# Two-layer graph network on one core: variance products in pairs, seed and scatters two steps sooner, update norm on VectorE, picks ahead of the message sum

## The chip, the cores and the metric

The kernel runs on one NeuronCore of one Trainium2 chip. The metric is the device time of one execution in microseconds (us), the median over several runs.

## The reference, cut to what matters

32 graphs of 512 nodes with 128 features pass through two layers. `adj` is sparse: about 1 entry in 16 is not zero.

```python
# layer 0
adj1 = adj + eye;  d = rsqrt(adj1.sum(2))
x = layernorm(x + (d[:, :, None] * adj1 * d[:, None, :]) @ (x @ W0) + b0)
# layer 1: a message for every pair (i, j)
m_j, m_i = x @ W1[:D], x @ W1[D:]
pre = m_j[:, None] + m_i[:, :, None] + b1            # b, i, j, o
msg = gelu(layernorm(pre) * g1 + be1)
agg = einsum('bijo,bij->bio', msg, adj)
upd = layernorm(concat([x, agg]) @ W2 + b2) * g2 + be2
out = layernorm(x + upd)
```

Only pairs with an edge count, so the kernel sorts the neighbours of each node into slots and computes the messages of these alone.

## The kernel before

**Work of one graph.** A graph is 4 tiles of 128 target nodes. A tile has 40 blocks of 128 neighbour slots in 7 units of 6, 6, 6, 6, 6, 5 and 5 blocks, so a graph is 28 units, and the program advances one unit per *step* (0 to 27 within a graph; step 27 is followed by step 0 of the next). Each engine runs `steps(cx, i)` in its own order. All waits are semaphores, and an engine works strictly in its own program order, so an instruction that waits holds everything behind it.

In step i, for unit numbers counted the same way:

- TensorE (PE): `agg` of unit i-4 (L1262, messages times `spread`); then `prepare` (the next graph's work) and `sort` (the next tile's); then `z` of unit i (L1296 and L1300: `mi_g` gathered by the one-hot `pick`, into one of two PSUM buffers). `z` of unit i waits for VectorE's sum of unit i-2 (`c_z`) and for the picks of unit i (`c_pick`).
- ScalarE (ACT): gelu of unit i-3 (L646); `r_sb` and `tmp` of unit i-1 (L657, L661: the neighbour's half of the message, scaled); then `prepare` and `sort`.
- VectorE (DVE): the sum of unit i-2 (L993 or L996: `msg = z + tmp`, after ACT's `tmp`); the picks of unit i+1 (L1022, L1017); the spreads of unit i-2 (L1054, L1050). Between these stand five slots, `others(0)` to `others(4)`, for small work of `prepare`, `sort`, `finish` and the statistics: slot 0 right after the sum, slot 1 after the first pick, slot 2 after all picks.
- GpSimd (POOL): powers for the norms, edge masks, and the scatters of sorted neighbour rows to DRAM (L460). SyncE (SP) loads them back.

**`prepare` of the next graph** runs 8 steps ahead: its step s is the program's step s - 8 (s = 15 is step 7). The numbers `S_...` (L57 to L60) say at which s each piece is done, and `F_...` number the fills of the one PSUM bank `p_ps` that most of its products share, in their order: a product waits until ACT or DVE has emptied the fill before. The pieces here:

- variance products `S_V` (L1183), 4 blocks of 128x512 through `p_ps`, emptied by ACT into `var` (L584) with the bias `norm_j`; `norm_j` comes from products with `sqj` (`S_NRM`, L1172, L572).
- `S_SEED`: ACT changes its function table, takes the reciprocal root of all `var` at once (L590), and changes the table back at the next gelu (L646). Then, per block jt: ACT squares (`half`, L595, s = `S_SEED` + jt), DVE multiplies (L877, slot 0 of s = `S_ROOT` + jt), ACT squares again (L598, same s), DVE writes `stage` (L880, slot 0 of s = `S_ROOT` + jt + 1), POOL scatters (s = `S_SCATTER` + jt).
- `mj_g` and `mi_g` (`S_MJ`, `S_MI`), and the overflow count (`S_OVER`, `S_OVERS`).

**`sort` of the next tile** repeats every 7 steps on the PSUM bank `t_ps`: edges (L1195), roots (L1201), ranks (L1205, emptied by ACT into `rank` at L609), transposed ranks (L1209), heavy rows (L1214). The first pick of a tile waits for its `rank`. With the numbers here `rank` of the next tile is made in steps 5, 12, 19 and 26, and the picks of its first unit in steps 6, 13, 20 and 27.

**`finish`** normalises the graph before: in step 9 ACT makes `res` (L625, 4 instructions) after DVE's `shift2` (L900).

A tile whose nodes have too many neighbours goes through `overflow`, in which PE, DVE and ACT wait for one another; this input has 7 such rounds.

## Time and profile before

| | us |
|---|---|
| median of 3 runs | 3912.49 (3911.11 to 3913.35) |
| the profiled execution: time | 3909.49 |
| its span, first to last instruction | 3907.7 |
| busy in the span: PE, ACT, DVE, POOL | 3529.1, 3459.9, 3161.0, 1620.8 |
| DMA queues' share of 16 engines | 15.0% hardware, 7.0% software |
| mean granted TensorE clock | 0.981 of full speed |
| chain that ended last | PE 63%, ACT 19%, DVE 8%, issue 7%, POOL 2% |

Three engines are busy for 81 to 90% of the span, so no single one explains it; the shares are means over steps with different limits, and what a change is worth has to be read from the steps that it touches.

### The profile page before, as it was taken

What the parts mean: (1) busy time and instruction counts of PE and PEld (TensorE: products, weight loads), DVE (VectorE), ACT (ScalarE), POOL (GpSimd) and SP (SyncE); (2) the same over time, 40 slices, a digit from 0 to 9 for tenths busy, and PEclk for the clock granted to TensorE, in tenths of its full rate; (3) what the DMA queues carried; (4) which work ended last, traced back from release to release, by engine and by line L of the source; (5) the groups of instructions that cost most, each with busy time, mean ns of one, the idle gap of its engine ahead of it and who ended that gap; (6) DMA issues with size and microseconds to landing.
All of it is one profiled execution on the core that took longest, in us unless ns stands there. A gap on an engine that the chain in (4) does not pass through costs nothing.

```text
span 3907.7 us, 93731 instructions
## 1 busy us (share of the span) xinstructions
PE 3529.1 (90%) x29118; PEld 3210.3 (82%) x29119; DVE 3161.0 (81%) x7117; ACT 3459.9 (89%) x9481; POOL 1620.8 (41%) x1206
## 2 busy tenths in 40 slices
...
GB/s 35 84 85 78 86 45 70 74 88 86 80 35 64 88 78 61 58 68 88 81 85 51 54 82 88 79 83 48 67 77 88 85 82 53 65 68 88 74 66 15
DMA packets 305534, 276.55 MB, mean 71 GB/s; under 512 B 16688, under 2 KB 263984, under 8 KB 304944
## 3 DMA queue, kind: packets, MB, share of 16 engines
q1 hardware_dynamic: 272176, 168.59, 15.0%
...
## 4 chain that ended last, share of the span: by engine, by line
PE 63%; ACT 19%; DVE 8%; issue 7%; POOL 2%; DVEq 1%; DMA 0%; ACTq 0%; SPq 0%; POOLq 0%; PEldq 0%
PE agg_even_ps L1262 11%; PE z_even_ps L1300 10%; PE z_odd_ps L1300 9%; PE agg_odd_ps L1262 8%; ACT tmp L661 6%; PE p_ps L1183 3%; PE p_ps L1116 3%; ACT msg L646 3%; PE z_even_ps L1296 3%; PE z_odd_ps L1296 2%; DVE msg L996 2%; ACT root L590 2%; DVE pick L1022 1%; DVE spread L1054 1%; POOL table L460 1%
## 5 line engine op out<-in xcount | busy, mean ns | idle before, releaser
L661 ACT ACTIVATE tmp<-nbr,r_sb 128x128 f32<-128x128 f32 x4864 | 1519.6, 389 | 29.2
L1022 DVE SCALAR_TENSOR_TENSOR pick<-rank,root_p 128x512 f32<-128x512 bf16 (+3 forms) x1664 | 935.9, 591 | 16.4 <-ACT rank L609 16.4
L1054 DVE SCALAR_TENSOR_TENSOR spread<-rankT,nbr 128x512 f32<-128x512 bf16 (+3 forms) x1664 | 905.2, 572 | 0.0
L460 POOL DMA_INDIRECT table<-stage,row_id x512 | 720.0, 1406 | 363.2 <-issue 326.7
L646 ACT ACTIVATE msg<-msg 128x768 f32<-128x768 f32 (+1 forms) x896 | 727.0, 811 | 35.5 <-issue 18.6
L1262 PE MATMUL agg_odd_ps<-spread,msg 128*128 128x128 f32 x5120 | 652.2, 277 | 37.7 <-issue 23.2
L1300 PEld LDWEIGHTS z_odd_ps<-mi_g,pick 128*128 128x128 f32 x5120 | 626.5, 192 | 30.1 <-issue 0.5
L1300 PEld LDWEIGHTS z_even_ps<-mi_g,pick 128*128 128x128 f32 x5120 | 625.5, 192 | 30.2 <-issue 0.7
L1262 PEld LDWEIGHTS agg_odd_ps<-spread,msg 128*128 128x128 f32 x5120 | 610.0, 193 | 46.5 <-issue 27.9
L1300 PE MATMUL z_odd_ps<-mi_g,pick 128*128 128x129 f32 x5120 | 646.8, 276 | 0.0
L1300 PE MATMUL z_even_ps<-mi_g,pick 128*128 128x129 f32 x5120 | 645.7, 275 | 0.0
L1262 PE MATMUL agg_even_ps<-spread,msg 128*128 128x128 f32 x5120 | 645.2, 275 | 0.0
L1262 PEld LDWEIGHTS agg_even_ps<-spread,msg 128*128 128x128 f32 x5120 | 608.4, 192 | 0.0
L996 DVE TENSOR_TENSOR msg<-z_odd_ps,tmp 128x768 f32<-128x768 f32 x320 | 305.1, 953 | 313.9 <-ACT tmp L661 313.0
L466 POOL TENSOR_TENSOR rank_heavy<-rank,behind 128x256 bf16<-128x256 bf16 x128 | 114.5, 895 | 852.9 <-ACT rank L609 852.2
L996 DVE TENSOR_TENSOR msg<-z_even_ps,tmp 128x768 f32<-128x768 f32 x320 | 305.1, 953 | 77.3 <-ACT tmp L661 76.4
L426 POOL TENSOR_SCALAR edge<-adj_g 128x512 bf16<-128x512 f32 x128 | 261.0, 2065 | 40.4 <-ACT edge L530 40.4
L1296 PE MATMUL z_even_ps<-be_split,ones_b 128*128 128x387 bf16 (+1 forms) x896 | 215.1, 322 | 45.2 <-DVE msg L996 42.6
L993 DVE TENSOR_TENSOR msg<-z_even_ps,tmp 128x384 f32<-128x384 f32 (+1 forms) x256 | 112.4, 480 | 141.4 <-ACT tmp L661 124.6
L1296 PE MATMUL z_odd_ps<-be_split,ones_b 128*128 128x387 bf16 (+1 forms) x896 | 215.2, 322 | 8.6 <-DVE msg L996 8.4
L477 POOL TENSOR_TENSOR res<-res,vecs 128x512 f32<-128x512 f32 x32 | 54.7, 1710 | 353.7 <-ACT res L625 353.7
L405 POOL TENSOR_TENSOR y_y<-y_v,minus_half 128x4 f32<-128x4 f32 x32 | 55.0, 1720 | 265.2 <-DVE y_v L820 265.2
...
## 6 DMA issues: line engine op xcount, KB each, us to landing
...
nbr_root<-table SPq DMA_DIRECT2D x128, 256.0 KB, 4.0
nbr_heavy<-table SPq DMA_DIRECT2D x128, 128.0 KB
...
table<-stage,row_id POOLq DMA_INDIRECT x512
...
```

What stands on the lines that cost most here:

```text
L426: last = pool.tensor_scalar(edge[:, it, :], adj_g[:, it, :], 0.0, 0.0, ALU.is_equal, ALU.is_equal)
L460: pool.indirect_dma_start(table[q], bass.IndirectOffsetOnAxis(ap=row_id[:, jt * TB + it:jt * TB + it + 1], axis=0), stage[:, jt, it, :], N ...
L646: act.activation(msg[:, c % MSGS, 0:size, :], msg[:, c % MSGS, 0:size, :], ACT.Gelu).then_inc(c_msg, 1)
L661: last = act.activation(tmp[:, c % 2, n - FROM[u], :], half_row, ACT.Identity, scale=r_sb[:, c % 2, n - FROM[u]:n - FROM[u] + 1])
L996: last = dve.tensor_tensor(msg[:, c % MSGS, :, :].rearrange("p (h k) d -> p h k d", h=2), z_cols[c % 2][:, :, :, 0:D], tmp[:, c % 2, :, :] ...
L1022: ins = dve.scalar_tensor_tensor(into.rearrange("p k n -> p (k n)"), rank[:, it, span], float(MARK + t), root_p[:, it, span], ALU.is_equal ...
L1054: ins = dve.scalar_tensor_tensor(into, rankT[:, it, jt:jt + count, :], float(MARK + t), nbr[:, it, jt:jt + count, 0:P], ALU.is_equal, ALU. ...
L1116: last = mm(dst, stage[:, mt, it, 0:P], sup[:, mt, :], start=(mt == 0), stop=(mt == TB - 1))
L1183: mm(p, mjT[:, jt * P:(jt + 1) * P], miT[:, :], start=True, stop=True).then_inc(p_fill, 1)
L1262: last = mm(agg_ps[it % 2][:, 0, 0:P], msg[:, c % MSGS, n - FROM[u], :], spread[:, n % RING, :], start=(n == 0), stop=True, skip_group_che ...
L1296: mm(z[:, h, 0:some, :].rearrange("p k w -> p (k w)"), ones_b[:, :], be_split[:, 0:some, :].rearrange("p k w -> p (k w)"), start=True, sto ...
L1300: last = mm(z[:, w // 3, w % 3, :], pick[:, n % RING, :], mi_g[:, q, it, :], start=False, stop=True, skip_group_check=True)
```

## The change

1. The four variance products are made two in one step (s = 15, 15, 16, 16), alternately in `p_ps` and in `agg_ps[1]`, which is idle in these steps. The `norm_j` products move to the bank `t_ps` and stand behind the products of s = 15 on PE; ACT's `norm_j` also waits for the heavy rows' product in that bank.
2. `S_SEED` goes from 19 to 17, `S_ROOT` from 21 to 19, `S_SCATTER` from 22 to 20; `S_MJ` from 19 to 17, `S_MI` from 20 to 21, `S_OVER` from 21 to 18, `S_OVERS` from 26 to 20.
3. `res` is made by DVE (4 `tensor_scalar`, slot 2 of step 9) and no longer by ACT; `shift2` goes.
4. DVE's step begins with the picks of unit i+1; `others(0)` comes after the first of them, and the sum of unit i-2 after all of them, followed by `others(1)` and `others(2)`.

```diff
-S_V = (15, 16, 17, 18)
-S_HB, S_MJ, S_MI, S_SEED, S_ROOT, S_SCATTER, S_OVER, S_OVERS = 18, 19, 20, 19, 21, 22, 21, 26
+S_V = (15, 15, 16, 16)
+S_HB, S_MJ, S_MI, S_SEED, S_ROOT, S_SCATTER, S_OVER, S_OVERS = 18, 17, 21, 17, 19, 20, 18, 20
...
+        v_banks = (p_ps, agg_ps[1], p_ps, agg_ps[1])
...
                 if s == S_NRM:
                     act.wait_ge(p_norm, a + 1)
-                    act.activation(norm_j[:, :], agg_ps[1][:, 0, NORM:NORM + TB], ACT.Identity, scale=1.0 / D).then_inc(p_normed, 1)
+                    if not is_int(a, 1):
+                        act.wait_ge(t_fill, (a * TB - (TB - 1)) * NR + (R_HEAVY + 1))
+                    act.activation(norm_j[:, :], t_ps[:, 0, NORM:NORM + TB], ACT.Identity, scale=1.0 / D).then_inc(p_normed, 1)
...
-                if s == Z_RUN + 2:
-                    act.wait_ge(e_shift2, e + 1)
...
-                        last = act.activation(res[:, it, :], u_sb[:, it, :], ACT.Identity,
-                                              bias=shift2[:, it:it + 1], scale=z_y[:, it:it + 1])
...
                 if (s, slot) == (Z_RUN + 2, 2):
                     dve.wait_ge(z_seq, (e + 1) * POWS)
-                    dve.scalar_tensor_tensor(shift2[:, :], mv2[:, :, 0], -1.0, z_y[:, :], ALU.mult, ALU.mult).then_inc(e_shift2, 1)
...
+                        last = dve.tensor_scalar(res[:, it, :], u_sb[:, it, :], mv2[:, it, 0:1], z_y[:, it:it + 1], ALU.subtract, ALU.mult)
...
-                c = i - 2
-                if cx.known(c) and c < PC:
-                    size = SIZES[where(c)[2]]
-                    dve.wait_ge(c_tmp, g + (c + 1))
...
-                others(0)
                 made = 0
                 for c in ((0, 1) if cx.first and i == 0 else (i + 1,)):
...
                         if made == 1:
-                            others(1)
+                            others(0)
...
+                c = i - 2
+                if cx.known(c) and c < PC:
+                    size = SIZES[where(c)[2]]
+                    dve.wait_ge(c_tmp, g + (c + 1))
...
+                others(1)
                 others(2)
...
+                for jt in range(TB):
+                    if s == S_V[jt]:
+                        pe.wait_ge(p_ev, a * NF + max(F_V[0], F_V[jt] - 1))
+                        mm(v_banks[jt][:, 0, :], mjT[:, jt * P:(jt + 1) * P], miT[:, :], start=True, stop=True, skip_group_check=True).then_inc(p_fill, 1)
                 if s == S_NRM:
-                    pe.wait_ge(p_ev, a * NF + (F_MJT + 1))
                     if not is_int(a, 1):
-                        pe.wait_ge(p_normed, a)
+                        pe.wait_ge(t_ev, (a * TB - (TB - 1)) * NR + (R_RANKT + 1))
```

**DVE, step 13 and the start of step 14, in the loop over pairs of graphs.** Line numbers are each kernel's own; before, L996 and L993 are sums, L1022 picks, L1054 spreads, L877 and L880 the seed's products. Before:

```order
L996 TENSOR_TENSOR msg<-z_odd_ps,tmp 128x768
L877 SCALAR_TENSOR_TENSOR half<-var,half 128x512
L1022 SCALAR_TENSOR_TENSOR pick<-rank,root_p 128x512
L904 BN_STATS stats<-res 128x6
L1022 SCALAR_TENSOR_TENSOR pick<-rank,root_p 128x512
L907 BN_AGGR mv<-stats 128x2
L1054 SCALAR_TENSOR_TENSOR spread<-rankT,nbr 128x512
L971 BN_AGGR mv<-stats 128x2
L904 BN_STATS stats<-res 128x6
L1054 SCALAR_TENSOR_TENSOR spread<-rankT,nbr 128x512
L907 BN_AGGR mv<-stats 128x2
L993 TENSOR_TENSOR msg<-z_even_ps,tmp 128x384
```

The same step of the changed kernel (L1004 picks, L875 `stage`, L872 `half`, L1025 the sum, L1053 spreads):

```order
L1004 SCALAR_TENSOR_TENSOR pick<-rank,root_p 128x512
L875 SCALAR_TENSOR_TENSOR stage<-half,root 128x4x128
L872 SCALAR_TENSOR_TENSOR half<-var,half 128x512
L1004 SCALAR_TENSOR_TENSOR pick<-rank,root_p 128x512
L1025 TENSOR_TENSOR msg<-z_odd_ps,tmp 128x768
L903 BN_STATS stats<-res 128x6
L906 BN_AGGR mv<-stats 128x2
L1053 SCALAR_TENSOR_TENSOR spread<-rankT,nbr 128x512
L970 BN_AGGR mv<-stats 128x2
L903 BN_STATS stats<-res 128x6
L1053 SCALAR_TENSOR_TENSOR spread<-rankT,nbr 128x512
L906 BN_AGGR mv<-stats 128x2
```

The sum that opened the step now stands fifth, behind two picks and two products of the seed.

**PE, steps 7 and 8, in the first pair of graphs.** L1183 is a variance product, L1172 the `norm_j` products, L1214 the heavy rows; L1296 and L1300 are z, L1262 agg. Before:

```order
L1262 MATMUL agg_even_ps<-spread,msg 128x128 x6
L1172 MATMUL agg_odd_ps<-ones,sqj 128x1 x4
L1183 MATMUL p_ps<-miT,mjT 128x512
L1214 MATMUL t_ps<-lower,edge_heavy 128x128
L1296 MATMUL z_odd_ps<-be_split,ones_b 128x387 x2
L1300 MATMUL z_odd_ps<-mi_g,pick 128x129 x6
L1262 MATMUL agg_even_ps<-spread,msg 128x128 x6
L1183 MATMUL p_ps<-miT,mjT 128x512
```

The changed kernel (L1261 agg, L1170 variance, L1175 `norm_j`, L1213 heavy, L1295 and L1299 z):

```order
L1261 MATMUL agg_even_ps<-spread,msg 128x128 x6
L1170 MATMUL p_ps<-miT,mjT 128x512
L1170 MATMUL agg_odd_ps<-miT,mjT 128x512
L1175 MATMUL t_ps<-ones,sqj 128x1 x4
L1213 MATMUL t_ps<-lower,edge_heavy 128x128
L1295 MATMUL z_odd_ps<-be_split,ones_b 128x387 x2
L1299 MATMUL z_odd_ps<-mi_g,pick 128x129 x6
L1261 MATMUL agg_even_ps<-spread,msg 128x128 x6
L1170 MATMUL p_ps<-miT,mjT 128x512
L1170 MATMUL agg_odd_ps<-miT,mjT 128x512
```

Two variance products stand in each of the two steps, and the `norm_j` products have gone behind the first two.

## Rows read from the trace of the kernel before

**Rows 1.** Windows, one graph: stretch, then busy us of PE, PEld, DVE, ACT, POOL, clock.

```profile
2643.40:2758.20 114.80, 106.91 (x896) 97.47 (x893) 95.17 (x211) 105.95 (x292) 50.31 (x37) 1.00 0.24 75
2683.90:2699.50 15.60, 13.39 (x117) 12.25 (x116) 9.71 (x19) 14.87 (x31) 4.92 (x7) 1.00 0.01 2
2703.53:2719.41 15.88, 13.78 (x114) 12.61 (x114) 15.67 (x32) 15.55 (x47) 10.49 (x9) 1.00 0.27 100
```

**Rows 2.** Timeline of ACT, same graph, steps 7 to 13: start, us, instruction, [idle before].

```profile
2671.19 0.15 ACT L572 ACTIVATE norm_j<-agg_odd_ps 128x4 f32<-128x4 f32 x1
2672.02 0.69 ACT L584 ACTIVATE var<-p_ps,norm_j 128x512 f32<-128x512 f32 x1 [0.68 <-PE p_ps L1183]
...
2677.53 0.16 ACT L657 COPY r_sb<-z_even_ps 128x6 f32<-128x6 f32 x1 [0.28 <-PE z_even_ps L1300]
...
2679.50 1.64 ACT L625 ACTIVATE res<-u_sb,shift,z_y 128x128 f32<-128x128 f32 x4
...
2688.59 0.58 ACT L569 COPY mj_g<-p_ps 128x512 f32<-128x512 f32 x1 [0.58 <-PE p_ps L1163]
...
2697.63 0.56 ACT L578 COPY mi_g<-p_ps 128x512 f32<-128x512 f32 x1
2698.10 0.63 ACT L595 ACTIVATE half<-root 128x512 f32<-128x512 f32 x1
2698.63 0.57 ACT L609 CAST rank<-t_ps 128x512 bf16<-128x512 f32 x1
...
2701.50 0.71 ACT L598 ACTIVATE half<-half,cube_col 128x512 f32<-128x512 f32 x1
```

**Rows 3.** Timeline of DVE, same graph, steps 13 and 14.

```profile
2697.76 0.96 DVE L996 TENSOR_TENSOR msg<-z_odd_ps,tmp 128x768 f32<-128x768 f32 x1 [4.99 <-ACT tmp L661]
2698.63 0.68 DVE L877 SCALAR_TENSOR_TENSOR half<-var,half 128x512 f32<-128x512 f32 x1
2699.23 0.69 DVE L1022 SCALAR_TENSOR_TENSOR pick<-rank,root_p 128x512 f32<-128x512 bf16 x1
2699.84 0.29 DVE L904 BATCH_NORM_STATS2 stats<-res 128x6 f32<-128x128 f32 x1
2700.04 0.90 DVE L1022 SCALAR_TENSOR_TENSOR pick<-rank,root_p 128x512 f32<-128x512 bf16 x1
...
2702.49 0.85 DVE L993 TENSOR_TENSOR msg<-z_even_ps,tmp 128x384 f32<-128x384 f32 x2
```

**Rows 4.** Timeline of PE, same graph, steps 8 and 14 to 18.

```profile
2674.81 1.02 PE L1183 MATMUL p_ps<-miT,mjT 128*128 128x512 f32 x2
2675.67 0.49 PE L1296 MATMUL z_even_ps<-be_split,ones_b 128*128 128x387 bf16 x2
...
2703.53 0.50 PE L1296 MATMUL z_even_ps<-be_split,ones_b 128*128 128x387 bf16 x2
...
2706.60 0.50 PE L1296 MATMUL z_odd_ps<-be_split,ones_b 128*128 128x387 bf16 x2
...
2710.84 0.50 PE L1296 MATMUL z_even_ps<-be_split,ones_b 128*128 128x387 bf16 x2 [1.29 <-DVE msg L996]
...
2719.41 0.49 PE L1296 MATMUL z_even_ps<-be_split,ones_b 128*128 128x387 bf16 x2
```

**Rows 5.** Timeline, all engines, same graph, step 27.

```profile
2751.87 0.95 DVE L996 TENSOR_TENSOR msg<-z_odd_ps,tmp 128x768 f32<-128x768 f32 x1
2751.93 0.56 ACT L609 CAST rank<-t_ps 128x512 bf16<-128x512 f32 x1
```

**Rows 6.** Timeline of DVE behind a round of overflow: next sum, next two picks.

```profile
2158.90 0.96 DVE L996 TENSOR_TENSOR msg<-z_even_ps,tmp 128x768 f32<-128x768 f32 x1 [0.29 <-DVE o_slotT L941]
2159.77 1.28 DVE L1022 SCALAR_TENSOR_TENSOR pick<-rank,root_p 128x512 f32<-128x512 bf16 x2
```

**Rows 7.** Timeline of PE, start-up: a variance product with nothing beside it.

```profile
84.97 2.08 PE L1183 MATMUL p_ps<-miT,mjT 128*128 128x512 f32 x2 [0.78 <-ACT var L584]
```

**Rows 8.** Window around an overflow round, columns as in Rows 1.

```profile
2153.00:2157.00 4.00, 2.21 (x11) 1.92 (x12) 0.82 (x4) 1.95 (x5) 1.89 (x2) 0.57 0.20 57
```

More of the change, by code:

```diff
@@ L234, in adj_resnorm_kernel @@
             sem(f"c_{n}") for n in ("pick", "spread", "zp", "r", "tmp", "z", "msg", "agg"))
-        (e_agg, e_aggc, e_u, e_uc, e_st2, e_shift2, e_upd, e_scaled, e_res, e_st3, e_shift3, e_out, e_store) = (
-            sem(f"e_{n}") for n in ("agg", "aggc", "u", "uc", "st2", "shift2", "upd", "scaled", "res", "st3", "shift3",
+        (e_agg, e_aggc, e_u, e_uc, e_st2, e_upd, e_scaled, e_res, e_st3, e_shift3, e_out, e_store) = (
+            sem(f"e_{n}") for n in ("agg", "aggc", "u", "uc", "st2", "upd", "scaled", "res", "st3", "shift3",
                                     "out", "store"))
@@ L583, in prepare @@
                             act.wait_ge(p_new, a * TB - (TB - jt - 1))
-                        act.activation(var[:, jt, :], p, ACT.Relu, bias=norm_j[:, jt:jt + 1], scale=2.0 / D).then_inc(p_ev, 1)
+                        act.activation(var[:, jt, :], v_banks[jt][:, 0, :], ACT.Relu, bias=norm_j[:, jt:jt + 1], scale=2.0 / D).then_inc(p_ev, 1)
                 if s == S_SEED:
@@ L619, in finish @@
             def finish(e, q, s):
-                if s == Z_RUN + 2:
-                    act.wait_ge(e_shift2, e + 1)
-                    if not is_int(e, 1):
-                        act.wait_ge(e_out, e)
-                    for it in range(TB):
-                        last = act.activation(res[:, it, :], u_sb[:, it, :], ACT.Identity,
-                                              bias=shift2[:, it:it + 1], scale=z_y[:, it:it + 1])
-                    last.then_inc(e_upd, 1)
                 if s == GC - AHEAD + S_X + 3:
@@ L899, in finish @@
                     dve.wait_ge(z_seq, (e + 1) * POWS)
-                    dve.scalar_tensor_tensor(shift2[:, :], mv2[:, :, 0], -1.0, z_y[:, :], ALU.mult, ALU.mult).then_inc(e_shift2, 1)
+                    if not is_int(e, 1):
+                        dve.wait_ge(e_out, e)
+                    for it in range(TB):
+                        last = dve.tensor_scalar(res[:, it, :], u_sb[:, it, :], mv2[:, it, 0:1], z_y[:, it:it + 1], ALU.subtract, ALU.mult)
+                    last.then_inc(e_upd, 1)
                 for it in range(TB):
```

37 lines of the change are left out of this document (16 added, 21 removed).

## Prediction

> **What bounds the kernel now.** I read four views: windows over one graph without overflow, then the timelines of ACT, DVE and PE inside it, from step 7 to step 18. The graph takes 114.80 us, of which PE is busy 106.91, ACT 105.95 and DVE 95.17 [rows 1]. PE is thus the bound over most of the graph and idles 7.9 us of it. The idling lies around the seed: from 2683.90 to 2699.50 PE has 13.39 of 15.60 us and ACT 14.87, with DVE at only 9.71; from z(14) at 2703.53 to z(18) at 2719.41 PE has 13.78 of 15.88, while DVE has 15.67 and ACT 15.55 [rows 1]. So in the first stretch ACT holds the others up (DVE waits 4.99 us for ACT's `tmp` before the sum of unit 11 [rows 3]), and in the second DVE does: z(16) waits 1.29 us for a sum [rows 4]. What the change is worth is decided in these eight steps, and the quantity to follow is when z(18) can start, since behind it PE is the bound again and a time won or lost stays.
>
> **ACT up to the rank.** The first pick of the tile that starts at unit 14 needs `rank`, whose eviction by ACT ends at 2698.63 + 0.57 = 2699.20 [rows 2]. I count ACT's work from `norm_j` (2671.19) to there.
> - `norm_j` starts later: the `norm_j` products now follow two variance products instead of going ahead of one. A variance product holds PE for 2675.67 - 2674.81 = 0.86 us [rows 4]; two of them, less the little that the heavy rows cost, put `norm_j` some 1.65 later.
> - Work that leaves the stretch: `res`, which takes about 1.54 of its 1.64 us when the next instruction overlaps it, and `mi_g`, 2698.10 - 2697.63 = 0.47. Waits that should go, since ACT then never catches up with PE: 0.68, 0.28 and 0.58, together 1.54 [rows 2].
> - Work that enters: with `S_SEED` and `S_ROOT` two steps sooner, two more first squares (0.53 each, 2698.63 - 2698.10) and two second squares (0.61 each, of a row of 0.71) now stand ahead of the rank: 2.28 [rows 2].
> - Sum: +1.65 - 1.54 - 0.47 - 1.54 + 2.28 = +0.4. The rank ends near 2699.5, where it was. If one of the waits stays, it is up to 0.6 later; if `norm_j` is not late, 1.6 sooner.
>
> So ACT's relief (1.54 us per graph) is not felt in this stretch: it is spent on squares that now come ahead of the rank.
>
> **DVE in steps 13 and 14, the term that decides.** Before, the sum of unit 11 opened step 13 at 2697.76, before the rank was there [rows 3]. Now it is fifth, behind a pick that cannot start before the rank. Spacings from row to row are 0.60 for a pick, a `half` or a `stage`, 0.87 for a six-block sum and 0.77 for a five-block sum [rows 3]. From 2699.5: pick 0.60, `stage` 0.60, `half` 0.60, pick 0.60, sum 0.87, which ends at 2702.8; z(13) needs this sum, which before had ended by 2697.76 + 0.87 = 2698.6 [rows 3]. Then statistics and spreads, 0.20 (2700.04 - 2699.84) and 1.62 (2702.49 - 2700.87), one pick, `stage` and `half`, 1.80, and the sum of unit 12, 0.77: it ends at 2707.1. z(14) needs this sum, and it began at 2703.53 [rows 4]. **z(14) is 3.6 us later.** Counted in the same way, the sums of units 13 to 16 end near 2710.1, 2712.9, 2716.2 and 2718.9, since `stage` and `half` are through two steps sooner; z(15) to z(18), at 3.3 us a step, are not held up by them.
>
> From z(14) to z(18) PE then works without waiting. Its busy time of 13.78 [rows 1] is the upper bound; it counts ends that are modelled and stretch where PE waits. The lower bound is four steps like the one from z(14) to z(15), which has no sort work in it: 4 x (2706.60 - 2703.53) = 12.3 [rows 4]. Edges and roots stand in two of the four, so I take 13.3, nearer to the upper end. z(18) then starts at 2720.4 in place of 2719.41: +1.0, **of which I take +0.9**, since later waits in the graph can absorb a little. Bounds: -0.4 (12.3, and a rank 0.4 sooner) and +1.7 (13.78, and 0.2 later). Of 32 graphs 31 prepare a successor: 31 x 0.9 = +28, from -12 to +53.
>
> **The other tiles.** At steps 6, 20 and 27 the first pick waits for a rank as well. At step 27 the sum starts at 2751.87 and the rank ends at 2751.93 + 0.56 = 2752.49, 0.62 later [rows 5]; the sum now waits this long and two picks more. Part of it reaches PE: +0.2 per graph, from 0 to 0.6, so +6 (0 to 19). At 6 and 20 the sums run well ahead of z, and I take nothing.
>
> **Overflow.** After each of the 7 rounds all engines start together, and DVE's first act was the sum at 2158.90 with two picks of 1.28 after it [rows 6]. Now the picks go first: about 1.0 each time, +7 (0 to 9).
>
> **Edits that I cost at nothing.** `res` on DVE: four operations of 128x128, which lie between the 0.20 of the statistics and the 0.90 of a long pick [rows 3], so 0.8 to 3.6 us per graph; they stand in step 9, to which the seed's table load and root now move, with the 5.9 us in which DVE had nothing to do (15.60 - 9.71 [rows 1]). If that cover were gone, at most 1.2 per graph would reach z. The scatters, four indirect DMAs from POOL two steps sooner, are read back only in the next graph; POOL is busy 50.31 of 114.80 us [rows 1], so what they pass in its queue is not late, and SP's loads behind them start no earlier. `S_MJ`, `S_MI` and `S_OVER` move products of under 1.5 us into steps where PE waits anyway (`S_MI` stands ahead of z(13), which now waits). At the start of the run nothing lies beside the preparation: a variance product took 2.08 us and waited 0.78 for ACT [rows 7]. Pairs in two banks save the waits but put `norm_j` behind: -1, from -3 to +0.6. The last graph's `res` is off ACT: -1.
>
> **Sum.** 28 + 6 + 7 - 1 - 1 = +39 on the profiled execution's 3909.5, so 3948.5; the median of the runs is 3.0 above that execution, which gives **3951**. With all bounds, 3897 to 3993.
>
> **Rivals.**
> Faster: *DVE uses its idle time and never binds.* For it speaks that DVE waits 4.99 us ahead of the sum [rows 3], time in which picks could be made, and that it was full from z(14) to z(18) [rows 1]. If z(14) is no later than now, PE runs 13.3 from 2703.5 and z(18) starts at 2716.8, 2.6 sooner: 31 x 2.6 = 81, with the ends of the run about 85 less: 3828. It decides this way if the rank ends before about 2696, or if ACT turns out to be 2 us or more sooner; a part of that gives 3830 to 3900. Against it: in step 13 the pick has to wait for the rank, by the count above. Chance 0.24.
> No change: *the change does not move z(18).* The rank comes 1 us sooner than counted, the sums are late by 2.1, and this only takes the place of the 2.1 us in which PE waits between z(14) and z(18) now (15.88 - 13.78 [rows 1]). 3905 to 3920, chance 0.14.
> Much slower: *the clock drops in the new waits.* Around overflow rounds, where PE waits for other engines, the granted clock is 0.57 over 4 us [rows 8], the lower of its two levels (1.2 against 2.4 GHz). PE's waits before z(13) and z(14) grow by over 3 us in all. If each graph lost what the 4 us window lost, 0.43 x 4 = 1.7 us, that is 53: 4004. Against it: with waits of up to 1.29 in a graph the clock is 1.00 in every window of it [rows 1]. Chance 0.08.
> The Trainium skill ("TensorE: Matmul & The Clock Gate", Part 1) calls the throttled state the default, which activity lifts. By that rule a graph whose idling is gathered into two long waits is worse off than one with the same idling in many short ones; the trace agrees in the overflow rounds, and does not show it in any graph without them.
>
> **How the numbers follow.** The forecast has 0.54, the rivals 0.24, 0.14 and 0.08. A measurement of this kernel tells some 0.2% from no change, about 8 us. Faster is 0.24, same 0.14, slower 0.62 (forecast and clock). The forecast's own range is 3897 to 3993. To hold 8 in 10 the range goes down into the upper part of the faster rival, to 3870, and up to 3990: left out are half of that rival, 0.12, and the clock rival, 0.08.
>
> **What would show it.** Right: DVE waits for ACT's rank before the first pick at steps 13 and 27; z(13) and z(14) wait for sums by 2 us or so, and z(16) no longer does; from z(14) to z(18) PE takes 12.3 to 13.8; ACT's busy time falls by some 48 us (31 x 1.54) and DVE's rises by 25 or more; a graph takes near 115.7 instead of 114.8. Wrong: z(14) starts without a wait for DVE, or the rank ends 2 us or more sooner against z(8), or the granted clock falls below 1.00 in a graph without overflow.

## The result and the profile after

The changed kernel takes 3971.18 us (median of 4 runs, 3968.94 to 3973.85) against 3911.8 in the same session: ratio 1.0148, 95% interval 1.0136 to 1.016. It is slower, as forecast, by 59 us where 39 were forecast, and the time lies inside the forecast's range (3870 to 3990).

The profile's page of the changed kernel, its span, busy times and three of its costliest groups (busy us, mean ns, then idle before, with what ended most of it):

```profile
span 3972.1 us, 93699 instructions
...
PE 3538.3 (89%) x29118; PEld 3232.2 (81%) x29119; DVE 3114.4 (78%) x7213; ACT 3428.0 (86%) x9353; POOL 1535.9 (39%) x1206
...
L1004 DVE SCALAR_TENSOR_TENSOR pick<-rank,root_p 128x512 f32<-128x512 bf16 (+3 forms) x1664 | 905.2, 570 | 352.1 <-ACT rank L612 321.3
...
L1025 DVE TENSOR_TENSOR msg<-z_odd_ps,tmp 128x768 f32<-128x768 f32 x320 | 304.2, 951 | 217.8 <-ACT tmp L656 217.4
...
L1295 PE MATMUL z_even_ps<-be_split,ones_b 128*128 128x387 bf16 (+1 forms) x896 | 217.7, 325 | 115.9 <-DVE msg L1025 63.5
```

The same group of picks in the kernel before:

```profile
L1022 DVE SCALAR_TENSOR_TENSOR pick<-rank,root_p 128x512 f32<-128x512 bf16 (+3 forms) x1664 | 935.9, 591 | 16.4 <-ACT rank L609 16.4
```

ACT is busy 32 us less than before although the run is longer. DVE now idles 321 us in front of picks, waiting for `rank`, where it idled 16 us; its waits for `tmp` in front of sums fell from 517 us to 242. How long DVE idles does not say what a wait costs: in a graph without overflow it waits some 10 us for ranks, but only 0.7 of them in step 13. The others lie in steps 6, 20 and 27 (2.5, 2.3 and 4.5 us), and there a z is at most 0.5 us later for it. The waits that count are those of z for sums, 51 us in all before and 153 us in the changed kernel.

To see where a graph loses, I set the start of each z of the two kernels side by side, counted from the graph's own z(0). The table gives how much later each z starts than in the kernel before (us, medians over ten graphs without overflow that are the first of their pair, the first and last pair left out; "end" is the next graph's z(0)). The later columns belong to the experiments.

| | changed | sum first | with filler | step 11 | picks first alone | slot 0 behind | tiles | both |
|---|---|---|---|---|---|---|---|---|
| z(8) | 1.63 | 1.63 | 1.63 | 1.63 | 0.00 | 1.63 | 1.63 | 1.66 |
| z(10) | 1.17 | 1.17 | 1.27 | 1.24 | 0.00 | 1.22 | 1.20 | 1.25 |
| z(11) | 2.41 | 3.37 | 3.37 | 2.41 | 0.00 | 3.37 | 2.41 | 3.41 |
| z(12) | 3.20 | 1.51 | 1.51 | 1.48 | 0.00 | 1.51 | 3.20 | 1.55 |
| z(13) | 3.43 | 0.30 | 0.30 | 0.20 | 2.99 | 2.17 | 2.06 | 0.24 |
| z(14) | 4.09 | 1.25 | 1.24 | 1.04 | 3.66 | 3.03 | 2.90 | 1.42 |
| z(15) | 4.04 | 2.75 | 1.37 | 1.18 | 3.81 | 3.52 | 3.01 | 2.96 |
| z(18) | 1.73 | 0.49 | -0.34 | -0.53 | 3.24 | 1.81 | 0.75 | 0.65 |
| end | 1.90 | 0.50 | -0.26 | -0.49 | 4.20 | 2.11 | 0.96 | 0.94 |

The column of the changed kernel has the forecast's shape: z(14) about 4 us late, more than half of it made good by z(18), the rest kept. Single graphs scatter about these medians: the ends of the ten lie 1.2 to 3.2 us late in the changed kernel. The second graphs of a pair end 2.18 late in the median: they are 0.48 late already after steps 0 to 2.

The timeline of DVE in the changed kernel, steps 12 to 14 of the graph of [rows 3] (a second graph of its pair, z(8) at 2714.85, so its clock stands 39.18 ahead of that of [rows 3]):

```profile
2731.69 0.69 DVE L875 SCALAR_TENSOR_TENSOR stage<-half,root 128x512 f32<-128x512 f32 x1 [1.34 <-ACT half L601]
2732.30 0.68 DVE L872 SCALAR_TENSOR_TENSOR half<-var,half 128x512 f32<-128x512 f32 x1
2732.90 0.49 DVE L1004 SCALAR_TENSOR_TENSOR pick<-rank,root_p 128x128 f32<-128x128 bf16 x2
2733.30 0.42 DVE L999 SCALAR_TENSOR_TENSOR pick<-rank_heavy,root_p 128x256 f32<-128x256 bf16 x1
2733.64 0.95 DVE L1025 TENSOR_TENSOR msg<-z_even_ps,tmp 128x768 f32<-128x768 f32 x1
...
2736.96 0.69 DVE L1004 SCALAR_TENSOR_TENSOR pick<-rank,root_p 128x512 f32<-128x512 bf16 x1 [0.73 <-ACT rank L612]
2737.57 0.75 DVE L875 SCALAR_TENSOR_TENSOR stage<-half,root 128x512 f32<-128x512 f32 x1
2738.24 0.68 DVE L872 SCALAR_TENSOR_TENSOR half<-var,half 128x512 f32<-128x512 f32 x1
2738.84 0.74 DVE L1004 SCALAR_TENSOR_TENSOR pick<-rank,root_p 128x512 f32<-128x512 bf16 x1
2739.51 0.94 DVE L1025 TENSOR_TENSOR msg<-z_odd_ps,tmp 128x768 f32<-128x768 f32 x1
...
2744.02 0.87 DVE L1022 TENSOR_TENSOR msg<-z_even_ps,tmp 128x384 f32<-128x384 f32 x2
```

Two waits of DVE are to be seen, each with a sum behind it. In step 13 the first pick waits for the rank, and the sum of unit 11 starts at 2739.51. In step 12, `stage` in slot 0 waits 1.34 us for ACT's second square, with the sum of unit 10 behind it. What ACT had done by then (its timeline, same graph):

```profile
2718.73 0.59 ACT L570 COPY mj_g<-p_ps 128x512 f32<-128x512 f32 x1
2719.33 1.28 ACT L593 ACT_TABLE_LOAD   x1
2720.62 2.00 ACT L593 ACTIVATE root<-var,eps_col 128x2048 f32<-128x2048 f32 x1
...
2729.02 1.86 ACT L656 ACTIVATE tmp<-nbr,r_sb 128x128 f32<-128x128 f32 x6
2730.79 0.24 ACT L672 COPY u_sb<-agg_even_ps 128x128 f32<-128x128 f32 x1
2730.93 0.72 ACT L601 ACTIVATE half<-half,cube_col 128x512 f32<-128x512 f32 x1
...
2733.47 1.86 ACT L656 ACTIVATE tmp<-nbr,r_sb 128x128 f32<-128x128 f32 x6
2735.23 0.71 ACT L601 ACTIVATE half<-half,cube_col 128x512 f32<-128x512 f32 x1
2735.84 0.61 ACT L598 ACTIVATE half<-root 128x512 f32<-128x512 f32 x1
2736.36 0.56 ACT L612 CAST rank<-t_ps 128x512 bf16<-128x512 f32 x1
```

The `tmp` of unit 10 was through at 2730.8, that of unit 11 at 2735.3; their sums started 2.8 and 4.2 us later. The rank ends at 2736.92, 22.1 after z(8); before it was 23.5 after z(8) [rows 2, 4], and z(8) is now 2.1 later in this graph, 0.5 of it from steps 0 to 2. Without these 0.5 the rank comes 0.2 later in the graph than it did, so it is at nearly the same place. TensorE's timeline there, the z's and one wait in each:

```profile
2734.64 0.45 PE L1295 MATMUL z_even_ps<-be_split,ones_b 128*128 128x387 bf16 x2 [1.55 <-DVE msg L1025]
...
2740.51 0.44 PE L1295 MATMUL z_odd_ps<-be_split,ones_b 128*128 128x387 bf16 x2
...
2744.95 0.50 PE L1295 MATMUL z_even_ps<-be_split,ones_b 128*128 128x387 bf16 x2 [1.48 <-DVE msg L1022]
...
2758.57 0.49 PE L1295 MATMUL z_even_ps<-be_split,ones_b 128*128 128x387 bf16 x2
```

z(12) and z(14) wait for sums. Most graphs show such a wait before z(13) too (1.3 to 1.5 us); in this one no wait is named there, but z(13) starts at 2740.51, just as the sum of unit 11 ends (2739.51 + 0.94). From z(14) to z(18) TensorE needs 13.62 us with no wait for a sum named, where before it took 15.88 [rows 1, 4].

### The profile page after: what moved, and what is told of

Read it like the earlier page. It is cut to its first block, busy times and chain, and to the rows that moved or that the text cites. A ratio compares the mean times of both kernels' runs of the same rounds, so it can differ in the third digit from the quotient of the medians.

```text
span 3972.1 us, 93699 instructions
## 1 busy us (share of the span) xinstructions
PE 3538.3 (89%) x29118; PEld 3232.2 (81%) x29119; DVE 3114.4 (78%) x7213; ACT 3428.0 (86%) x9353; POOL 1535.9 (39%) x1206
## 3 DMA queue, kind: packets, MB, share of 16 engines
q14 instruction: 295, 2.41, 0.2%
## 4 chain that ended last, share of the span: by engine, by line
PE 56%; ACT 20%; DVE 11%; issue 10%; POOL 1%; ACTq 1%; DVEq 1%; DMA 0%; SPq 0%; POOLq 0%; PEldq 0%
PE z_even_ps L1299 11%; PE agg_even_ps L1261 9%; PE agg_odd_ps L1261 9%; PE z_odd_ps L1299 8%; ACT tmp L656 7%; PE z_even_ps L1295 3%; ACT msg L641 3%; DVE msg L1025 2%; PE z_odd_ps L1295 2%; DVE pick L1004 2%; ACT root L593 2%; PE p_ps L1115 2%; PE p_ps L1102 1%; DVE msg L1022 1%; DVE spread L1053 1%
## 5 line engine op out<-in xcount | busy, mean ns | idle before, releaser
L1004 DVE SCALAR_TENSOR_TENSOR pick<-rank,root_p 128x512 f32<-128x512 bf16 (+3 forms) x1664 | 905.2, 570 | 352.1 <-ACT rank L612 321.3
L1053 DVE SCALAR_TENSOR_TENSOR spread<-rankT,nbr 128x512 f32<-128x512 bf16 (+3 forms) x1664 | 868.1, 549 | 0.0
L461 POOL DMA_INDIRECT table<-stage,row_id x512 | 659.6, 1288 | 386.9 <-issue 376.6
L1261 PE MATMUL agg_odd_ps<-spread,msg 128*128 128x128 f32 x5120 | 664.2, 280 | 62.9 <-ACT msg L641 37.0
L1261 PEld LDWEIGHTS agg_odd_ps<-spread,msg 128*128 128x128 f32 x5120 | 622.7, 196 | 71.7 <-ACT msg L641 43.4
L1299 PEld LDWEIGHTS z_even_ps<-mi_g,pick 128*128 128x128 f32 x5120 | 635.7, 195 | 30.9 <-issue 1.7
L1299 PE MATMUL z_even_ps<-mi_g,pick 128*128 128x129 f32 x5120 | 656.3, 278 | 0.0
L1299 PEld LDWEIGHTS z_odd_ps<-mi_g,pick 128*128 128x128 f32 x5120 | 625.3, 192 | 30.0 <-issue 0.3
L1261 PE MATMUL agg_even_ps<-spread,msg 128*128 128x128 f32 x5120 | 647.1, 276 | 0.0
L1299 PE MATMUL z_odd_ps<-mi_g,pick 128*128 128x129 f32 x5120 | 646.0, 275 | 0.0
L1261 PEld LDWEIGHTS agg_even_ps<-spread,msg 128*128 128x128 f32 x5120 | 610.2, 193 | 0.0
L1025 DVE TENSOR_TENSOR msg<-z_odd_ps,tmp 128x768 f32<-128x768 f32 x320 | 304.2, 951 | 217.8 <-ACT tmp L656 217.4
L467 POOL TENSOR_TENSOR rank_heavy<-rank,behind 128x256 bf16<-128x256 bf16 x128 | 127.9, 1000 | 794.1 <-ACT rank L612 793.4
L1295 PE MATMUL z_even_ps<-be_split,ones_b 128*128 128x387 bf16 (+1 forms) x896 | 217.7, 325 | 115.9 <-DVE msg L1025 63.5
L1025 DVE TENSOR_TENSOR msg<-z_even_ps,tmp 128x768 f32<-128x768 f32 x320 | 302.5, 945 | 2.1 <-ACT tmp L656 2.1
L435 POOL COPY stage<-mj_g 128x512 f32<-128x512 f32 x128 | 105.2, 863 | 410.7 <-ACT mj_g L570 410.7
L1295 PE MATMUL z_odd_ps<-be_split,ones_b 128*128 128x387 bf16 (+1 forms) x896 | 214.3, 321 | 40.4 <-DVE msg L1025 37.6
L1295 PEld LDWEIGHTS z_even_ps<-be_split,ones_b 128*128 128x128 bf16 x896 | 74.0, 98 | 171.5 <-DVE msg L1025 73.1
L652 ACT COPY r_sb<-z_odd_ps 128x6 f32<-128x6 f32 x448 | 71.6, 160 | 83.9 <-PE z_odd_ps L1299 77.0
```

Source lines behind the costliest of these rows:

```text
L435: last = pool.tensor_copy(stage[:, jt, :, P:2 * P], mj_g[:, jt, :].unsqueeze(1).to_broadcast([P, TB, D]))
L461: pool.indirect_dma_start(table[q], bass.IndirectOffsetOnAxis(ap=row_id[:, jt * TB + it:jt * TB + it + 1], axis=0), stage[:, jt, it, :], N ...
L467: pool.tensor_tensor(rank_heavy[:, at(k), :, :], rank[:, at(k), 0:HEAVY_W].unsqueeze(1).to_broadcast([P, HEAVY_TILES * HEAVY_T, HEAVY_W]), ...
L1004: ins = dve.scalar_tensor_tensor(into.rearrange("p k n -> p (k n)"), rank[:, it, span], float(MARK + t), root_p[:, it, span], ALU.is_equal ...
L1025: last = dve.tensor_tensor(msg[:, c % MSGS, :, :].rearrange("p (h k) d -> p h k d", h=2), z_cols[c % 2][:, :, :, 0:D], tmp[:, c % 2, :, :] ...
L1053: ins = dve.scalar_tensor_tensor(into, rankT[:, it, jt:jt + count, :], float(MARK + t), nbr[:, it, jt:jt + count, 0:P], ALU.is_equal, ALU. ...
```

## The experiments

Two theories stood against each other. ORDER: the loss comes from sums that now stand behind picks, the rank and slot 0. BURST: it comes from ScalarE's table loads, root and squares, moved into steps 9 to 12.

**The sum first again** (VectorE's order as before, all else as changed):

```diff
+                c = i - 2
...
+                others(0)
                 made = 0
                 for c in ((0, 1) if cx.first and i == 0 else (i + 1,)):
...
-                            others(0)
+                            others(1)
...
-                others(1)
                 others(2)
```

> The change with VectorE's order put back: the sum of unit i-2 opens the step, then slot 0, the picks, and slots 1 and 2; pairs, seed, scatters and update norm stay as changed. Theory ORDER (the loss comes from sums that stand behind picks, the rank and the seed's products): the sum of unit 11 follows its tmp at once, z(14) is no more than 1 us later than in the kernel before, and with half and stage out of VectorE's way two steps sooner z(18) comes 1 to 2.5 us sooner: 3840 to 3890 us, faster than the kernel before. Rival BURST (the loss comes from the seed's table loads, root and squares, now in steps 9 to 12 where z had no reserve): z(11) stays 2.4 us later and most of the loss stays: 3940 to 3970 us.

Measured: 3901.68 us, ratio 0.9967 (0.9956 to 0.9978). The order alone accounts for some 70 us, more than the whole loss: ORDER holds. The 3840 to 3890 that I expected did not come. The sum of unit 11 now starts before the rank is there. In this run's graph with z(8) at 2319.49 the rank ends 22.1 after it, at 2341.6:

```profile
2340.98 0.94 DVE L995 TENSOR_TENSOR msg<-z_odd_ps,tmp 128x768 f32<-128x768 f32 x1
...
2343.04 0.67 DVE L1021 SCALAR_TENSOR_TENSOR pick<-rank,root_p 128x512 f32<-128x512 bf16 x1
```

The table shows that z(14) is 1.25 late in place of 4.09. It shows as well that z(11) is even later (3.37, made good in part by z(12) and nearly all by z(13)), and that between z(14) and z(15) 1.5 us are lost again.

**The new order alone**, on the kernel before: item 4 of the change and nothing else.

```diff
-                            others(1)
+                            others(0)
...
+                c = i - 2
...
+                others(1)
                 others(2)
```

> The kernel before with nothing but VectorE's new order (picks and slot 0 ahead of the sum). Theory ORDER: the sum of unit 11 waits for the rank at 2699.2 of the old trace and for three operations of 0.6 us, z(14) is 2.5 us later, and since VectorE has half and stage until step 17, z(18) is 1.5 to 2.5 us later: 3960 to 3990 us. Rival BURST: within 10 us of the kernel before.

Measured: 4049.68 us, ratio 1.0347 (1.033 to 1.0365). The direction is ORDER's, the size twice what was expected. DVE waits 8.57 us in step 13 of a graph, and the sum stands behind the pick:

```profile
1935.14 0.69 DVE L1005 SCALAR_TENSOR_TENSOR pick<-rank,root_p 128x512 f32<-128x512 bf16 x1 [8.57 <-ACT rank L609]
1935.75 1.10 DVE L877 SCALAR_TENSOR_TENSOR half<-var,half 128x512 f32<-128x512 f32 x1
...
1937.37 0.95 DVE L1026 TENSOR_TENSOR msg<-z_odd_ps,tmp 128x768 f32<-128x768 f32 x1
```

Here z(14) is 3.66 late and z(18) still 3.24: without the seed's shift VectorE keeps `half` and `stage` to step 17, and hardly anything is made good. Another 1.0 us is lost behind z(18), mostly in steps 22 and 23; why was not traced. And the granted clock falls in step 13 of all 31 graphs, to 0.50 to 0.69. Windows of this kernel, columns as in [rows 1], the 13.4 us up to a z(13) and the step behind it:

```profile
1925.00:1938.40 13.40, 8.14 (x71) 7.23 (x71) 4.83 (x9) 13.24 (x26) 3.86 (x5) 1.00 0.00 1
1938.40:1942.80 4.40, 4.40 (x26) 4.18 (x27) 4.40 (x14) 2.93 (x9) 0.00 (x0) 0.62 0.02 4
```

TensorE was busy 8.14 of 13.40 us at a granted clock of 1.00; then it was busy for all of 4.40 us at a mean of 0.62, in part at the lower of its two levels. It is the prediction's clock rival, in another kernel.

**Slot 0 behind the sum; the sum first at tile starts; both.** Picks stay ahead of the sum. The first edit moves `others(0)` behind the sum. The second puts the sum first in steps 6, 13, 20 and 27, so that no sum waits for a rank:

```diff
-                            others(0)
...
+                others(0)
                 others(1)
                 others(2)
```

```diff
+                if (i + 1) % UNITS == 0:
...
+                else:
```

> The change with the picks still ahead of the sum, but all small work of slot 0 (half, stage, edge products and others) behind the sum. Tells the share of the slot work from that of the rank. If the slot work is what delays the sums (1.2 us a step in steps 12 to 15), 1.0 to 1.5 us of each graph come back: 3920 to 3945 us. If the wait for the rank alone decides, under 0.4 us a graph: 3955 to 3971 us.

> The change with the sum first in the steps whose picks belong to a new tile (6, 13, 20, 27), so that no sum waits for a rank; in the other 24 steps picks and slot 0 go first. If the wait for the rank decides, 1.0 to 1.9 us of each graph come back, and the odd graphs lose the wait at step 27 too: 3905 to 3940 us. If the slot work decides, VectorE's queue is as long behind the rank as ahead of it and under 0.6 us a graph comes back: 3950 to 3971 us.

> The change with both parts of VectorE's delay taken out at once: in steps 6, 13, 20 and 27 the sum goes first, in the others only the picks stand ahead of the sum and slot 0 behind it. If rank and slot work hide each other (each edit alone brought back 0 and 1 us a graph), the two together bring back most of the 2.2 us: 3895 to 3925 us. If picks ahead of a sum cost by themselves, it stays above 3935 us. If picks ahead pay where no rank is waited for, it is below the run with the sum first, under 3895 us.

Measured: 3978.06 us (ratio 1.0158, 1.0141 to 1.0175), 3941.12 (1.0067, 1.0042 to 1.0091) and, both together, 3926.52 (1.0045, 1.0029 to 1.0061). The first alone brings nothing, the second 30 us, both 45. The table says why: with slot 0 behind the sum z(12) is 1.7 us sooner (1.51 late for 3.20), but z(13) then waits for the sum behind the rank (2.17 late), and the clock falls behind z(13) or z(14) in 20 of 31 graphs. With the sum first at the tile start, z(12) is still 3.20 late, and z(14) comes 1.2 sooner. The two waits lie one behind the other, and what is gained at one is waited out at the other. Either of my two accounts by itself ("the rank decides", "the slot work decides") falls. Against the run with the sum first, the run with both, in which picks still lead in 24 of 28 steps, takes 25 us more (each graph ends 0.4 to 0.8 us later). The clock falls behind z(14) in 18 graphs there against 15, so a part of the 25 may be the clock's; the two were not taken apart. Picks ahead in all these steps did not pay, though none of them needs a rank.

**The rank sooner on ScalarE.** In the changed kernel the rank is emptied right after the gelu, ahead of `r_sb`, `tmp` and the squares.

```diff
+                k_sort, t_sort = cx.sorted(i)
+                if k_sort is not None and t_sort == T_RANK:
+                    sort(cx.tiles + k_sort, k_sort, t_sort)
                 c = i - 1
...
-                if k is not None:
+                if k is not None and t != T_RANK:
```

> The change, with ScalarE emptying the rank right after its gelu, ahead of r_sb, tmp and the seed's squares, in the steps that make a rank (5, 12, 19, 26); VectorE still makes picks first. The rank then ends some 3 us sooner in step 12 and tmp 0.5 us later. Theory ORDER with the rank as the releaser: VectorE's picks of step 13 start 1 to 3 us sooner, z(13) and z(14) come 1 to 2.5 us sooner, and 1 to 2 us of each graph come back: 3905 to 3940 us. Rival (VectorE's amount of work in steps 12 to 14, or the seed on ScalarE, decides and the rank only stands at its end): under 0.5 us a graph, 3955 to 3975 us.

Measured: 4043.2 us, ratio 1.0329 (1.0312 to 1.0346): a miss. From z(8) to z(14) the graph does get 1.2 us shorter than in the changed kernel (1.26 lost for 2.46), with the rank 19.0 us after z(8) for 22.1. But in steps 5, 19 and 26 ScalarE now reaches the rank before TensorE has it and holds back its own `tmp`: `tmp` starts 2 to 4 us after the end of its z there, where 0.2 to 0.5 was usual. A graph ends 4.2 us late for 1.9 (second graphs of a pair 4.6 for 2.2), although 1.2 was gained at z(14), so some 3.3 us are lost in the other tiles. The rank was one of the releasers at step 13, worth about 1.2 us of the 2.5 that are lost between z(8) and z(14).

**The parts by themselves.** Update norm alone (item 3), pairs alone (item 1), and both without shift and order, on the kernel before:

```diff
-                        last = act.activation(res[:, it, :], u_sb[:, it, :], ACT.Identity,
-                                              bias=shift2[:, it:it + 1], scale=z_y[:, it:it + 1])
...
+                        last = dve.tensor_scalar(res[:, it, :], u_sb[:, it, :], mv2[:, it, 0:1], z_y[:, it:it + 1], ALU.subtract, ALU.mult)
```

```diff
-S_V = (15, 16, 17, 18)
+S_V = (15, 15, 16, 16)
...
+        v_banks = (p_ps, agg_ps[1], p_ps, agg_ps[1])
```

> The kernel before with only the update norm moved: VectorE makes res in step 9 by four tensor_scalar, ScalarE does not. ScalarE's chain up to the rank and to the tmp of unit 11 is 1.5 us shorter, VectorE was idle there. If ScalarE's seed stretch is what z(12) to z(14) wait for, 0.5 to 1.5 us of each graph go: 3865 to 3897 us. If VectorE binds right behind it from z(14) to z(18): under 0.3 us a graph, 3903 to 3913 us.

> The kernel before with only the variance products in pairs and two banks (norm_j behind the first two), seed and scatters where they were. The start of the run gets 4 to 6 us shorter (two of four rounds of 2.86 us between product and eviction go, norm_j is about 1 us later). In the loop the seed still begins at step 11, so z moves by less than 0.3 us a graph either way: 3897 to 3917 us.

> Pairs and the update norm on VectorE, with the kernel before's order on VectorE and the seed, scatters, mj_g, mi_g and the overflow count at their old steps: the change without its shift of two steps and without its new order. Against the run with the sum first (3901.7 us), which has the shift, it tells what the shift does. If the seed's burst in steps 9 to 12 costs what the relief brings (the even graphs fall to the lower clock at z(14)), this one is faster: 3860 to 3895 us. If the shift helps or does nothing: 3900 to 3915 us.

Measured: 3914.22 us (0.9999, 0.9989 to 1.0008), 3907.98 (0.9986, 0.9976 to 0.9995) and 3908.31 (0.9984, 0.9975 to 0.9994). The update norm does nothing: ScalarE is busy 35 us less (3424.8 for 3459.9), 1.1 us a graph, and this does not move z(14) by 0.02 us. Pairs alone leave the loop where it was (z(8) 1.63 late, z(10) already 0.05 early) and save 4.2 us before the first z. Against them the run with the sum first (0.9967) has the shift of the seed, which is thus worth about 6 us by the medians (the intervals of the ratios only just part). I had expected 24 to 74 us from that run against the kernel before.

**Does the clock take the shift's gain?** In the run with the sum first the step z(14) takes 3.2 us at clock 1.00 in 16 graphs and 4.6 at 0.63 or 0.64 in 15. Windows of that kernel, the two steps ahead of such a z(14) and its own:

```profile
2337.60:2346.90 9.30, 7.50 (x65) 6.82 (x65) 9.30 (x27) 9.20 (x25) 6.11 (x2) 1.00 0.06 22
2346.90:2351.60 4.70, 4.64 (x26) 4.58 (x27) 4.70 (x12) 4.48 (x15) 4.12 (x2) 0.64 0.24 87
```

I filled TensorE's waits in step 14 with products whose results nobody reads:

```diff
+                if s == S_MI + 1:
+                    pe.wait_ge(p_ev, a * NF + NF)
+                    mm(p, mjT[:, 0:P], miT[:, :], start=True, stop=True)
...
+                    for _ in range(8 if at(k) == 2 else 0):
+                        mm(p[:, 0:P], edge_heavy[:, :, :].rearrange("p k w -> p (k w)"), lower[:, :], start=True, stop=True)
```

> The run with the sum first, plus TensorE work that computes nothing new in step 14, where TensorE waits 0.81 us for the transposed rank and 1.05 us for the sum of unit 12: one more variance product (0.86 us) into the idle bank p_ps and the heavy rows' product eight more times (some 0.5 us). In that run 15 of 31 graphs show a granted clock of 0.63 to 0.82 from z(14) to z(15) and lose 1.4 us there, 0.9 us of it to the end. Theory CLOCK (the wait lets the clock fall, and that costs the even graphs): the clock stays at 1.00, the even graphs get as short against the kernel before as the odd ones, 15 x 0.9 = 13 us: 3883 to 3893 us. Rival (the drop is hidden behind VectorE or ScalarE): 3897 to 3908 us.

Measured: 3894.02 us, ratio 0.9956 (0.9941 to 0.997). The same place in a graph of that kernel, TensorE's timeline and the windows of steps 13 and 14:

```profile
2568.28 1.02 PE L1179 MATMUL p_ps<-miT,mjT 128*128 128x512 f32 x2
2569.24 0.62 PE L1217 MATMUL t_ps<-lower,edge_heavy 128*128 128x128 bf16 x8
...
2570.53 0.50 PE L1300 MATMUL z_even_ps<-be_split,ones_b 128*128 128x387 bf16 x2 [0.62 <-DVE msg L992]
```

```profile
2565.50:2570.53 5.03, 4.41 (x38) 3.39 (x36) 5.03 (x14) 4.97 (x14) 4.64 (x2) 1.00 0.12 42
2570.53:2573.72 3.19, 3.18 (x26) 2.92 (x27) 3.19 (x9) 2.96 (x10) 2.66 (x2) 1.00 0.19 72
```

The clock is 1.00 from z(14) to z(15) in all 31 graphs, the step takes 3.2 in all, and z(18) is 0.34 early where it was 0.49 late. In the trace the theory holds: the graphs together are 10.6 us shorter and the start 1.9, of 12.1 us between the profiled spans (3896.3 and 3884.2). The medians differ by 7.7 us, and the intervals of the two ratios overlap, so the size is the trace's. The graphs that had lost were not the even ones, as I had put it: of the 15, six are second graphs of a pair. The Trainium skill ("TensorE: Matmul & The Clock Gate", Part 1) calls the throttled state the default, which activity lifts; the trace agrees, with 0.63 behind the wait and 1.00 where the wait was filled.

**The seed one step sooner** instead of two, with the sum first:

```diff
-S_HB, S_MJ, S_MI, S_SEED, S_ROOT, S_SCATTER, S_OVER, S_OVERS = 18, 17, 21, 17, 19, 20, 18, 20
+S_HB, S_MJ, S_MI, S_SEED, S_ROOT, S_SCATTER, S_OVER, S_OVERS = 18, 17, 21, 18, 20, 21, 18, 20
```

> The run with the sum first, with the seed, its products and scatters one step sooner than in the kernel before instead of two (18, 20, 21). If the place of ScalarE's seed stretch sets z(11) to z(14), the waits move one step and the time lies between 3895 and 3912 us; if one step sooner avoids the fall of the clock at z(14), the even graphs lose 0.9 us less: 3885 to 3895 us.

Measured: 3990.15 us, ratio 1.0207 (1.0187 to 1.0228): a miss by 80 us, and not where I looked. Counted from z(0), z(18) is on time in the first graphs of a pair and 0.7 early in the second, but the step from z(23) to z(24) takes 6.7 us where the kernel before takes 4.17. There (DVE and POOL timelines of that kernel):

```profile
2425.82 3.23 DVE L1021 SCALAR_TENSOR_TENSOR pick<-rank,root_p 128x256 f32<-128x256 bf16 x2
...
2429.66 1.69 DVE L1053 SCALAR_TENSOR_TENSOR spread<-rankT,nbr 128x512 f32<-128x512 bf16 x2
```

```profile
2426.46 1.28 POOL L411 TENSOR_TENSOR pre_g<-x_g,vecs 128x512 f32<-128x512 f32 x1
2427.70 8.32 POOL L427 TENSOR_SCALAR edge<-adj_g 128x512 bf16<-128x512 f32 x4
```

POOL reaches `pre_g` 59.8 us after z(8), where it was at 52.9 in the run with the sum first, and it and `edge` now fall on VectorE's picks of step 23, two of which take 3.23 us. The start of `pre_g` alone does not tell the kernels apart: in the kernel before it starts 58.8 after z(8) and that step is not long. But there VectorE waits for a `tmp` until 59.9, and its two picks, which take 0.42 and 0.69 us, start only at 60.9, when `pre_g` is through (60.1). In this run the pick of 128x256 that runs beside `pre_g` takes 2.22 us (2.2 in 27 of 32 graphs) and one of 128x512 takes 1.09; in the run of the next experiment a pick of 128x512 beside `pre_g` takes 1.68 for 0.68. So these two picks beside `pre_g` took 5 and 2.5 times as long. That this makes the step long is still an argument and not shown: no edit moved `pre_g` alone.

**Picks ahead in one step only**, on top of the filler: in step 11, where VectorE waits 4.7 us and no rank is needed.

```diff
+                if i % GC == 11:
...
+                else:
```

> The run with the filler (3894.0 us), with picks and slot 0 ahead of the sum in step 11 alone, where VectorE waits 4.7 us for the tmp of unit 9 and the picks wait for no rank; in the other 27 steps the sum is first. Theory ORDER (picks ahead pay where VectorE is idle and cost where they wait for a rank or hold up a sum whose tmp is there): about 1.6 us of VectorE's work moves into the idle time, z(11) comes 1 us and z(14) 1 to 1.6 us sooner, and z(18) 0.8 to 1.5 us: 3845 to 3875 us. Rival (ScalarE's tmp binds as soon as VectorE does not): under 0.3 us a graph, 3884 to 3897 us.

Measured: 3890.27 us, ratio 0.9944 (0.993 to 0.9958), the fastest median of all (its interval overlaps that of the run with the filler, on which it stands), but short of the 3845 to 3875 expected. z(11) comes 0.96 sooner, as expected; z(12) to z(18) only 0.03 to 0.2. The sum of unit 10, which waited for nothing in the run with the filler, now waits 1.36 us for its `tmp`; the later sums wait for none and start 0.2 sooner. So the rival ("`tmp` binds as soon as VectorE does not") holds for the one sum at which the gain is lost.

## Why the prediction was right

- **What bounds, and where to look**: right. z(10) is 1.17 late, z(14) 4.09 and z(18) 1.73, and behind z(18) the loss stays. Putting back VectorE's order takes z(18) to 0.49 late in the first graphs of a pair and 0.35 early in the second.
- **ACT up to the rank, +0.4, end near 2699.5**: right. The rank ends 22.07 after z(8), which is 1.63 late: 2675.67 + 1.63 + 22.07 = 2699.37 (2699.20 before, so +0.2). The terms came too: `norm_j` is 1.60 later (1.65 forecast), and 0.33 is left of the 1.54 of waits that should go. That ScalarE's relief buys nothing was right as well (update norm alone: 0.9999).
- **DVE in steps 13 and 14, z(13) at 2702.8, z(14) at 2707.1, 3.6 late**: right: z(14) was 3.9 to 4.1 late. Put on the old trace's clock like the rank, the sums of units 11 to 16 end at 2702.8, 2707.3, 2710.2, 2712.9, 2716.2 and 2718.8, where 2702.8, 2707.1, 2710.1, 2712.9, 2716.2 and 2718.9 were forecast. One wait was missing: `stage` in slot 0 of step 12 waits 1.34 us for ScalarE's square, so z(12) was 3.2 late already. It hid behind the wait for the rank; that the numbers at z(13) fit in spite of it is luck.
- **From z(14) to z(18), 13.3 us, +1.0, taken as +0.9**: the term that was mis-sized. z(18) is 1.73 late in the first graphs of a pair, at the upper bound of +1.7. Of the 0.8 that it is more than +0.9, about 0.5 comes from z(14) (4.09 for 3.6), 0.3 from here (TensorE took 13.62) and 0.1 from later waits, which absorbed nothing. In 31 graphs this is about 26 us. The busy time of the old trace (13.78), called an upper bound, was nearly the value.
- **The other tiles, +0.2 a graph**: about right. The wait of step 27 makes the second graphs of a pair 0.48 later in steps 0 to 2; step 20's costs 0.45 at z(20), which is made good by z(23).
- **Overflow, +7**: wrong. After a round the wait came (z stands 1.11 us for the sum behind two picks), but the four graphs with one round are 0.7 to 1.4 longer, where the others are 1.9 (first of a pair) or 2.2 (second) in the median. The step with the round is itself 0.7 to 2.1 us shorter than before (11.36 to 12.74 for 12.67 to 13.87). In the run with the new order alone it is as long as before, so the order does not shorten it; what does stays open.
- **Start-up, -1**: wrong, -7.2 (first z at 134.08 for 141.24). Four rounds of product and eviction became two. ACT's timeline there, of the kernel before and of the changed one:

```profile
80.36 0.17 ACT L572 ACTIVATE norm_j<-agg_odd_ps 128x4 f32<-128x4 f32 x1 [1.14 <-PE agg_odd_ps L1172]
...
89.94 0.69 ACT L584 ACTIVATE var<-p_ps,norm_j 128x512 f32<-128x512 f32 x1 [2.17 <-PE p_ps L1183]
```

```profile
81.02 0.17 ACT L575 ACTIVATE norm_j<-t_ps 128x4 f32<-128x4 f32 x1 [2.86 <-PE t_ps L1175]
...
83.99 0.69 ACT L587 ACTIVATE var<-agg_odd_ps,norm_j 128x512 f32<-128x512 f32 x1 [0.17 <-PE agg_odd_ps L1170]
```

  The last `var` starts 2.97 us after `norm_j`, and before 9.58 us after it. Before, the products alone took 2.08 us each with a wait of 0.78 [rows 7], one after the other four times. I had that row and subtracted only the waits. Not all of the 7.2 need be this: in the profiled runs the first z lies between 134.0 and 138.1 with pairs and between 140.0 and 141.6 without, and pairs alone gave 4.2.
- **The sum**: 31 graphs lose 69.0 us in place of 41 (28 + 6 + 7), the start gives 7.2, the end costs 2.6 in place of giving 1: 64.4 between the profiled spans. The errors have opposite signs and partly cancel, so it is luck in part that the total lies as near to the forecast as it does.
- **The clock rival**: it did occur, and cost almost nothing here. The prediction's reading, that the clock falls in no graph without overflow, came from one graph; in the kernel before it is already 0.90, 0.78 and 0.83 in step 27 of three such graphs. In 10 of 31 graphs the clock is 0.71 or 0.72 from z(12) to z(13), a sign that was to show the forecast wrong; but that step takes 5.74 to 5.88 us there and 5.74 to 5.87 at 1.00 in all others but the first, since the sum of unit 11 sets its end. In 2 graphs it fell at z(14), with 4.5 and 4.6 us in place of 3.0. In the run with the sum first it cost time in earnest: 4.6 us for 3.2 in 15 graphs.
- **Signs**: three of those I named did not show as named. A graph takes 116.7 in place of 115.7, ACT's busy time fell by 32 us, not 48, and DVE's fell by 47 instead of rising. `res` is there, 35.4 us in all or 1.1 a graph (0.8 to 3.6 forecast), but other instructions got shorter, the one-block picks from a mean of 432 ns to 281. Groups of DVE by line and form, of the kernel before and of the changed one:

```profile
L1022 DVE SCALAR_TENSOR_TENSOR pick<-rank,root_p 128x128 f32<-128x128 bf16 x384 | 155.7, 432 | 0.0
```

```profile
L1004 DVE SCALAR_TENSOR_TENSOR pick<-rank,root_p 128x128 f32<-128x128 bf16 x384 | 91.6, 281 | 0.0
...
L898 DVE TENSOR_SCALAR res<-u_sb,mv,z_y 128x128 f32<-128x128 f32 x128 | 35.4, 339 | 1.2 <-POOL z_y L475 1.2
```

- **The faster rival** needed the rank before 2696; it did not come, and even with the sum first the kernel gained 12 us, not 85.
